# A two-layer transformer kernel: the first attention and the first feed-forward as one block of instructions

## The chip, the cores and the metric

The kernel runs on one core of a Trainium2 chip. The metric is the device time of one execution in microseconds (us). Five instruction streams run beside each other: PE (TensorE, the matmuls; PEld are its weight loads), ACT (ScalarE), DVE (VectorE), POOL (GpSimd) and SP (SyncE, which here issues all DMAs). They wait for each other with semaphores.

## The reference, cut to what matters

Two layers work on x of 4 batches x 512 tokens x 256 features. Layer 0 is a 16-head attention with a linear distance bias, then a feed-forward; layer 1 is a one-head attention, then a gated feed-forward whose weights are looked up in a table of 16 values. Each of the four parts is x = x + gate * part(norm(x) * (1 + scale) + shift). The middle of the kernel computes layer 0's feed-forward:

```python
amp = jax.nn.sigmoid(x @ amp_w + amp_b)
ph = jnp.tanh(x @ ph_w + ph_b) * math.pi
h = (jnp.cos(ph) + jnp.sin(ph)) * amp
for l in range(L):                       # L = 2
    e = h @ ent_w[l] + ent_b[l]          # 256 -> 1024
    ent = e @ ent_pw[l] + ent_pb[l]      # 1024 -> 256
    h = _layer_norm(h + ent, ln3_g[l], ln3_b[l])
    t = jnp.einsum('bsd,pdf->pbsf', h, path_w[l]) + path_b[l][:, None, None, :]
    mod = jnp.cos(phase[l]) + jnp.sin(phase[l])
    interf = jnp.sum(t * mod[:, None, None, :], axis=0)
    h = _layer_norm(h + interf, ln4_g[l], ln4_b[l])
```

## The kernel before, in words

Every float32 value that enters a large matmul is split into two float16 parts, high and low; `split3` (L99) adds three products (high-high, high-low, low-high). The high part is made by ACT, the low part by DVE or POOL.

The program is four blocks of instructions (`with nc.Block()`). All engines meet at the end of a block, and POOL clears semaphores there. Block 1 is attention 0: 64 steps, one for each batch and head, and two more steps that only finish (`run_steps`). In step n PE computes the scores, the next head's q and k, one tile of values, then the output product of head n-2 (L1236) and the context of head n-1 (L1251), which reads probabilities that SP turned with a DMA transpose. In each step DVE also does one group of the decoding of layer 1's looked-up weights (`decode_hot` L1014, `decode_add` L1023); in the two last steps it does four groups. In steps 61 and 62 SP loads the two halves of the tiles entwT and entpw of layer 0.

Block 2 is feed-forward 0, and the start of attention 1. Its weights are first multiplied together: stage weight 0 and 2 are `ent_w @ ent_pw` plus the identity (`stage_w`, L1611, float32 products of 128x256 over eight pieces, on PE), and stage weights 1 and 3 are the modulated `path_w` plus the identity. Each is centred over its columns (`weight` on ACT, L1493, `weight_centre` on DVE), scaled by the gain of the norm before it and split (`weight_hi`, `weight_lo`). Each has a bias row (`stage_row` L1625 on PE, `bias_row` L1510 on ACT, `row_mean` and `row_lo` on DVE); for an even stage this is a sum of eight products of ent_b with entpw and more. `z` (L1597) makes the 4 x 24 products of amp_w and ph_w, ACT applies sigmoid and tanh (`z_act`), DVE wraps the phase (`wrap`), ACT takes the sine, DVE multiplies (`sine_times`), and the result is split (`sine_hi` on ACT, POOL L1460 for one half, `sine_lo` on DVE for the other).

Then comes the stage loop: 16 units u, stage u // 4 of batch u % 4. A unit is four tiles of 128 tokens, each eight matmuls (L1693): six for the split product, and two that add the high and the low part of the bias row, a contraction over one row. DVE takes the statistics of the unit (L1830), POOL the inverse root (L1467), ACT the high part (L1570), DVE the low part (`low`, L1844), and SP turns both (`turn`, L1423), which lets the same batch go into the next stage four units later. In stage 3 DVE makes the gated product in place of the low part (`gated`, L1852). After the loop follow the norm of layer 1 (`ln2`: DVE statistics, POOL inverse root, DVE scaling L286, PE transposes L334, DVE modulation L295, ACT high, POOL low), and the projections of attention 1, two batches at first (L99). The weight wq1 of these projections is split by ACT inside the loop's end and by DVE (L1881) after the norm.

The order on every engine is written out by hand: what stands first in a stream and waits holds up what stands behind it.

Of the kernel before, what the change touches and what calls it, by code (L numbers as in the profile page):

```python
# [24 lines left out]
ds = bass.ds  # L25
# [77 lines left out]
def build(nc, A):  # L103
# [33 lines left out]
    ones16 = new("ones16", [1, P], F16)  # L137
# [113 lines left out]
    class LayerNorm:  # L251
# [4 lines left out]
        def __init__(self, tag, xq, tq, banks, layer, scale, shift):  # L256
            self.xq, self.tq, self.banks = xq, tq, banks
# [31 lines left out]
        def modulate(self, v, b0):  # L289
            for sl in range(2):  # L290
                b = 2 * b0 + sl
                for c in range(KT):
                    v.wait_ge(self.turned, 2 * KT + KT * b + c + 1)
                    v.wait_ge(self.lo, KT * b + c + 1)  # L294
                    v.tensor_scalar(self.tq[sl][:, c, :], self.banks[c][:, :],  # L295
# [30 lines left out]
        def tensor(self, pe, b0):  # L326
            for sl in range(2):
                b = 2 * b0 + sl
                for c in range(KT):
                    pe.wait_ge(self.tmp, KT * b + c + 1)  # L330
                    for t in range(TB):
                        if c == 0:
                            pe.wait_ge(self.xn, b * TB + t + 1)
                        ins = pe.transpose(self.banks[c][:, t * P:(t + 1) * P],  # L334
# [209 lines left out]
    st1 = layout(STAGE)  # L544
    bcol = st1("bcol", [P, 3 * H], F32)
    idx16 = st1("idx16", [P, IDXW], F16)
    osum = st1("osum", [P, TB, D], F32)
    pick = st1("pick", [BROWS, P], F16)
    alibi = [st1(f"alibi{i}", [P, S], F32) for i in range(2)]
    ctx_hi = st1("ctx_hi", [P, S], F16)  # L550
    MODS = st1.pos[0]
# [56 lines left out]
    def run_steps(e, step):  # L608
# [23 lines left out]
        for i in range(2):  # L632
# [4 lines left out]
                                  s_nstat, s_nvar, s_nrstd, s_nxq, s_nturn, s_ntq, s_nhi, s_nlo]  # L637

    with nc.Block() as block:
        @block.sync  # L640
        def _(sp):
# [75 lines left out]
            run_steps(sp, step)  # L717

        @block.gpsimd
        def _(g):  # L720
# [87 lines left out]
            run_steps(g, step)  # L808
            for sem in started:
                g.sem_clear(sem)  # L810

        @block.scalar
        def _(act):
# [81 lines left out]
            run_steps(act, step)  # L895

        @block.vector
        def _(v):
# [134 lines left out]

            def step(n, r, b, m, next_of, out_h, values, boundary, last, **_):
# [66 lines left out]
                if last:  # L1101
                    for r_ in (2 * r, 2 * r + 1):
                        decode_hot(NSTEP + r_, LUTN - 1, r_)
                        decode_add(NSTEP + r_, LUTN - 1, 0, r_)
                        decode_add(NSTEP + r_, LUTN - 1, 1, r_)
# [13 lines left out]
            for i in range(2):  # L1119
                v.wait_ge(s_oread, 2 * (B - 1) + i + 1)  # L1120
                xh = x[:, TB * (B - 1) + 2 * i:TB * (B - 1) + 2 * i + 2, :]
                v.tensor_tensor(xh, xh, osum[:, 2 * i:2 * i + 2, :], ALU.add).then_inc(s_xadd, 1)

        @block.tensor
        def _(pe):
# [42 lines left out]
            for u in first_values:  # L1168
                values_of(bank[first_bank[u]][:, :], 0, u, u * P)

            def step(n, r, b, next_of, ctx_h, out_h, values, bias, out_first, last, **_):
# [54 lines left out]
                if n == 2:  # L1226
                    pe.wait_ge(s_grow, 1)
                if out_h is not None:
# [16 lines left out]
                    ins.then_inc(s_omm, 1)  # L1245
                if ctx_h is not None:
# [10 lines left out]

    for sem in started:
        nc.release_semaphore(sem)

    b2a = layout(BIG)
    entwT.append(b2a("entwT1", [P, EC, D], F32))
    entpw.append(b2a("entpw1", [P, EC, D], F32))
    xq1 = b2a("xq1", [P, TB, D], F32)
    tq1 = b2a("tq1", [P, KT, S], F32)
    wst = [b2a("wst0", [P, KT, D], F32), path[:, 0, 0], b2a("wst1", [P, KT, D], F32), path[:, 1, 0]]
    brows = b2a("brows", [6, D], F32)
    browm = b2a("browm", [6, D], F32)
    wrow = b2a("wrow", [1, D], F32)
    assert b2a.pos[0] <= WV  # L1270
    b2w = layout(WV)
    fT_hi = b2w("fT_hi", [P, B, TB, KT, P], F16)
    fT_lo = b2w("fT_lo", [P, B, TB, KT, P], F16)
    assert b2w.pos[0] <= EXTRA
    b2x = layout(EXTRA + 2 * KT * CHUNK * 4)
    xn_hi = [b2x(f"xn_hi{i}", [P, TB, D], F16) for i in range(2)]
    xn_lo = [b2x(f"xn_lo{i}", [P, TB, D], F16) for i in range(2)]
    assert b2x.pos[0] <= WO
    b2 = layout(WO)
# [1069 lines left out]
```

## Time and profile before

| what | value |
|---|---|
| time, median of 3 runs (lowest to highest) | 979.88 us (979.46 to 980.03) |
| time of the profiled execution, its span | 984.56 us, 982.8 us |
| PE busy, share of the span | 902.3 us, 92% |
| DVE, ACT, POOL busy | 754.3 us (77%), 597.5 us (61%), 639.7 us (65%) |
| granted TensorE clock, mean | 0.964 of full speed |

The page's busy time of an engine counts its instructions, not its waits. The granted clock is 1.0 at full speed and 0.5 at the lower level. "[idle <- X]" behind a row of a timeline is the time for which the engine had nothing to do before the row, and what ended it.

### The profile page before, as it was taken

How to read it: one execution, taken by the hardware profiler on the slowest of the kernel's cores; microseconds unless marked ns; L12 is line 12 of the kernel's file. 1: busy time of each engine (PE TensorE's matmuls, PEld its weight loads, DVE VectorE, ACT ScalarE, POOL GpSimd, SP SyncE). 2: the span in 40 equal slices, each digit the busy share in tenths (PEclk: the TensorE clock that was granted, in tenths of full speed). 3: DMA queues.
4: the chain of work that ended last, by engine and by line, in shares of the span. 5: the costliest groups of instructions: out<-in, count | busy, mean ns of one | idle time of the engine just before them, and what ended most of it. 6: DMA issues, size and time to landing. Idle time of an engine off the chain costs nothing. (4 is left out here: it accounts for less than half of the span.)

```text
span 982.8 us, 16859 instructions
## 1 busy us (share of the span) xinstructions
PE 902.3 (92%) x5465; PEld 521.8 (53%) x5465; DVE 754.3 (77%) x1827; ACT 597.5 (61%) x1396; POOL 639.7 (65%) x802
## 2 busy tenths in 40 slices
PE   6998999999999999999999995997995888969998
PEld 4654556655565655565555653553553444534555
DVE  6778998898898889988988887554879766774322
ACT  4788778768768876787676872473340345524231
POOL 2668889989899998998898893311522523265321
PEclk9899999999999999999999997898997799989999
DMA  9455556434343444434443463200871004320001
GB/s 334 151 125 140 130 112 143 102 74 81 73 78 67 81 81 76 71 75 77 76 78 63 81 130 91 107 1 1 161 127 40 1 1 76 66 53 0 22 21 43
DMA packets 223562, 81.34 MB, mean 83 GB/s; under 512 B 215620, under 2 KB 215800, under 8 KB 222840
## 3 DMA queue, kind: packets, MB, share of 16 engines
q1 hardware_dynamic: 223480, 80.33, 38.0%
q8 instruction: 41, 0.67, 0.3%
q14 instruction: 41, 0.34, 0.1%
HBM read 25.74 MB, written 2.12 MB: 28 GB/s over the span
## 5 line engine op out<-in xcount | busy, mean ns | idle before, releaser
L767 POOL TENSOR_TENSOR parts<-prob,parts 128x512 f16<-128x512 f32 (+3 forms) x256 | 247.0, 984 | 10.5 <-ACT parts L854 0.3
L761 POOL TENSOR_SCALAR prob<-prob,sinv 128x512 f32<-128x512 f32 (+3 forms) x256 | 154.4, 603 | 67.9 <-DVE sinv L1063 47.8
L863 ACT ACTIVATE prob<-prob,smin 128x512 f32<-128x512 f32 (+3 forms) x256 | 140.5, 550 | 49.0 <-DVE smin L1044 48.8
L854 ACT ACTIVATE parts<-prob 128x512 f16<-128x512 f32 (+3 forms) x256 | 119.9, 468 | 57.6 <-POOL prob L761 49.8
L1044 DVE CUSTOM_DVE_ANT_0 prob<-bank,alibi 128x512 f32<-128x512 f32 (+3 forms) x256 | 110.9, 485 | 18.8 <-PE bank L99 11.8
L1251 PE MATMUL bank<-turned,v_hi 128*128 128x128 f16 (+3 forms) x512 | 105.1, 306 | 9.3 <-DMA turned<-parts 8.6
L99 PE MATMUL bank<-hT_hi,wqk_hi 128*128 128x512 f16 x256 | 98.0, 383 | 0.4 <-DVE hT_lo L535 0.3
L99 PE MATMUL bank<-hT_lo,wqk_hi 128*128 128x512 f16 x256 | 98.0, 383 | 0.0
L99 PE MATMUL bank<-hT_hi,wqk_lo 128*128 128x512 f16 x256 | 98.0, 383 | 0.0
L1014 DVE TENSOR_SCALAR onehot<-idx,entry,lutb 128x1072 f16<-128x1072 f16 x120 | 83.2, 734 | 0.1
L99 PE MATMUL bank<-k_hi,q_hi 128*128 128x512 f16 (+3 forms) x256 | 74.3, 303 | 6.3 <-DVE q_lo L973 6.2
L973 DVE SCALAR_TENSOR_TENSOR q_lo<-bank,bcol,q_hi 128x512 f16<-128x512 f32 x64 | 47.8, 748 | 39.9 <-ACT q_hi L831 39.6
L1236 PE MATMUL bank<-wo_hi,ctx_hi 128*128 128x256 f16 x256 | 70.5, 275 | 8.6 <-DVE ctx_lo L1059 5.6
L1251 PE MATMUL bank<-turned,v_lo 128*128 128x128 f16 (+3 forms) x256 | 78.1, 305 | 0.0
L99 PE MATMUL bank<-k_lo,q_hi 128*128 128x512 f16 (+3 forms) x256 | 77.5, 303 | 0.0
L99 PE MATMUL bank<-k_hi,q_lo 128*128 128x512 f16 (+3 forms) x256 | 74.0, 302 | 0.0
L1236 PE MATMUL bank<-wo_hi,ctx_lo 128*128 128x256 f16 x256 | 70.7, 276 | 0.0
L1236 PE MATMUL bank<-wo_lo,ctx_hi 128*128 128x256 f16 x256 | 70.6, 276 | 0.0
L747 POOL TENSOR_TENSOR alibi<-dist,slopes 128x512 f32<-128x512 f32 x64 | 66.3, 1036 | 0.1
L846 ACT ACTIVATE ctx_hi<-bank,bcol 128x512 f16<-128x512 f32 x64 | 43.4, 679 | 29.8 <-PE bank L1251 29.2
L1251 PEld LDWEIGHTS bank<-turned,v_hi 128*128 128x128 f16 x512 | 46.1, 99 | 27.1 <-DMA turned<-parts 14.8
L2168 POOL TENSOR_TENSOR mT_lo<-prod,mT_hi 128x512 f32 (+3 forms) x24 | 27.6, 1155 | 46.7 <-ACT mT_hi L2189 46.7
(298 smaller groups left out, 2376.9 us busy)
## 6 DMA issues: line engine op xcount, KB each, us to landing
turned<-parts SPq DMA_TRANSPOSE x272, 2.9
stage<-in_wqk SPq DMA_DIRECT2D x8, 512.0 KB, 4.2
idx<-in_idx SPq DMA_DIRECT2D x1, 2144.0 KB, 14.8
stage<-in_wv SPq DMA_DIRECT2D x4, 512.0 KB, 6.6
stage<-in_wo SPq DMA_DIRECT2D x4, 512.0 KB, 4.1
gate<-gate_rows SPq DMA_DIRECT2D x4, 512.0 KB, 4.4
wmod<-in_wmod SPq DMA_DIRECT2D x3, 512.0 KB, 8.3
wmod<-in_wmod SPq DMA_DIRECT2D x1, 1536.0 KB, 8.1
```

The source lines that it names most:

```text
L99: ins = pe.matmul(out, a, b, start=(i == 0), stop=(i == len(terms) - 1), **kw)
L747: g.tensor_tensor(alibi[slot][:], dist[:], slopes[:, ds(head, 1)].broadcast_to([P, S]), ALU.mult).then_inc(s_alibi, 1)
L761: g.tensor_scalar(part, part, sinv[:, t:t + 1], PS, ALU.mult, ALU.mult).then_inc(s_norm, 1)
L767: g.tensor_tensor(prob_part(1, t), prob[:, SOFF[t]:SOFF[t] + (t + 1) * P], prob_part(0, t), ALU.subtract).then_inc(s_plo0, 1)
L846: act.activation(ctx_hi[:], ctx_bank[:, :], ACT.Identity, bias=bcol[:, ds(2 * H + out_h, 1)]).then_inc(s_chi, 1)
L854: act.activation(prob_part(0, t), prob[:, SOFF[t]:SOFF[t] + (t + 1) * P], ACT.Copy).then_inc(s_phi0, 1)
L863: act.activation(part, part, ACT.Exp, bias=smin[:, t:t + 1], scale=-1.0, accum_out=ssum[:, t:t + 1]).then_inc(s_exp, 1)
L973: v.scalar_tensor_tensor(q_lo[:], q_bank[:, :], bcol[:, ds(head, 1)], q_hi[:], ALU.add, ALU.subtract).then_inc(s_qlo, 1)
L1014: v.tensor_scalar(out, idx16[:, r * DCHUNK:(r + 1) * DCHUNK], entry[:, ds(m, 1)], lutb[:, 1 + part, ds(m, 1)], ALU.is_equal, ALU.mult).the ...
L1044: v.tensor_tensor_reduce(prob[:, SOFF[t]:SOFF[t] + w], score_out[t], alibi[r % 2][:, S - w:S], 1.0 / (WS * WS), 3e38, ALU.add, ALU.min, sm ...
L1236: ins = pe.matmul(oa[t // 2][:, (t % 2) * D:(t % 2 + 1) * D], ch[:, t * P:(t + 1) * P], wh[:, out_h, :], start=(out_first and t % 2 == 0 a ...
L1251: ins = pe.matmul(ctx_bank[:, j * P:512], vp[:, slot, j, col:col + HD], turned_part(part, j), start=(j == 3 and i == 0), stop=(j == 0 and ...
```

## The change

Block 1 and block 2 become one block; three remain. The streams are written one behind the other, with waits in place of the block's end. In detail:

- PE computes stage weight 0 in pieces in steps 63 to 65 of attention 0, and z(0), z(1) in a row, then the turn of the last batch's tokens, z(2), rows 0 and 1, z(3), stage weight 2. Rows 2 and 3 stand inside the stage loop, before unit 2.
- POOL sums ent_b times entpw beforehand (`ent_products`), so an even bias row has one product in place of eight. It also scales wq1 in six pieces and makes their low parts within units 6 to 12; ACT makes the high parts there.
- The high and the low part of a bias row lie in two rows of one tile; a DMA (`join_row`) brings the low one there. One matmul over two rows replaces two over one.
- DVE's decode groups 2 and 3 stand after wrap(1) and after row_lo(1). The statistics of ln2 stand before those of the last unit; the scaling of ln2 for the first two batches is done by ACT. ln2's transposes use banks 2 and 3 first.
- z_act(3) stands before the only load of the sine table; before there were two more table loads. SP issues the loads of entpw and entwT of layer 1 behind the last transposes of attention.

```diff
+            def stage_w(i, first=0, last=2 * (EC + 1)):
+                l = i // 2
+                if first == 0 and l == 0:
+                    pe.wait_ge(s_ent[0], 64)
+                    pe.wait_ge(s_vlo, VALUE_UNITS)
...
+                for n in range(first, last):
+                    c, kc = n // (EC + 1), n % (EC + 1)
...
+    W_OUT = {NSTEP - 1: (0, 5), NSTEP: (7, 13), NSTEP + 1: (15, 18)}
+    W_CTX = {NSTEP - 1: (5, 7), NSTEP: (13, 15)}
...
+                if n in W_OUT:
+                    stage_w(0, *W_OUT[n])
                 if out_h is not None:
...
+                if n in W_CTX:
+                    stage_w(0, *W_CTX[n])
                 if ctx_h is not None:
...
+            pe.wait_ge(s_alo, 2)
+            pe.wait_ge(s_nlo, piece_done(len(NORMS) - 1, 3))
+            pe.wait_ge(s_masked, 4 * NSTEP)
             z(0)
+            z(1)
...
-            stage_w(0)
-            z(1)
             z(2)
             stage_row(0)
             stage_row(1)
             z(3)
             stage_w(2)
-            stage_row(2)
-            stage_row(3)
             for u in range(NU):
                 st, b = stage_of(u)
+                if u == 2:
+                    stage_row(2)
+                    stage_row(3)
...
-                    terms += [(ones16[:, :], br[:, st, :]) for br in (brow_hi, brow_lo)]
+                    terms.append((ones16[:, :], brow[:, st, :]))
...
-                    terms += [(cols[:, C_ENTB + l * EC + kc:C_ENTB + l * EC + kc + 1], entpw[l][:, kc, :])
-                              for kc in range(EC)]
+                    pe.wait_ge(s_entsum, ENT_OPS * (l + 1))
+                    terms.append((entry[:, 1:2], ent_sum[l]))
```

POOL's new function, called four times (two halves of each layer), and SP's:

```diff
+            def ent_products(l, half):
...
+                g.tensor_tensor(ent4, entpw[l][:, four, :], bias.unsqueeze(2).broadcast_to([P, 4, D]), ALU.mult
+                                ).then_inc(s_entsum, 1)
+                g.tensor_tensor(ent4[:, 0:2, :], ent4[:, 0:2, :], ent4[:, 2:4, :], ALU.add).then_inc(s_entsum, 1)
...
+            def join_row(i):
+                sp.wait_ge(s_rlo, i + 1)
+                sp.dma_start(brow[1:2, i, :], brow_lo[:, i, :]).then_inc(s_brow[i], 16)
+            join_row(0)
+            join_row(1)
+            sp.wait_ge(s_wlo2, 3 * KT)
+            turn(0)
+            join_row(2)
+            join_row(3)
+            for u in range(1, B):
+                turn(u)
```

The order on ACT between attention and the loop, before and after:

```diff
-            weight(1), weight(3), z_act(0), [high part of the last batch], weight(0), z_act(1),
-            weight_hi(1), weight_hi(3), weight_hi(0), z_act(2), bias_row(0), bias_row(1), [Sin table],
-            sine(0), sine(1), sine_hi(0), sine(2), sine_hi(1), [Sigmoid table], z_act(3), [Sin table],
-            sine_hi(2), weight(2), weight_hi(2), sine(3), bias_row(2), bias_row(3), sine_hi(3)
+            [in step 65: weight(1), weight(3), Sigmoid table], weight(0), z_act(0), weight_hi(1),
+            weight_hi(3), z_act(1), weight_hi(0), [high part of the last batch], z_act(2), bias_row(0),
+            bias_row(1), z_act(3), [Sin table], sine(0), sine(1), sine_hi(0), sine(2), sine_hi(1),
+            weight(2), sine(3), sine_hi(2), weight_hi(2), sine_hi(3); bias_row(2), bias_row(3) after unit 0
```

The order on DVE from the last batch's turned tokens to the loop, after: the two weight_centre of stages 1 and 3, the bias rows' modulation, weight_centre(0), weight_lo(1), weight_lo(3), modulation and low part of the last batch, wrap(0), weight_lo(0), wrap(1), decode group 2, wrap(2), row 0 and row 1 (mean and low), decode group 3, wrap(3), sine_times(0), sine_lo(0), sine_times(1), sine_times(2), sine_lo(1), weight_centre(2), sine_times(3), sine_lo(2), weight_lo(2), sine_lo(3). Rows 2 and 3 follow low(0).

## Rows read from the trace of the kernel before

**Rows 1.** Windows: stretch, its length, each engine's busy us, clock, DMA share, GB/s.
```profile
612.00:616.60 4.60, 0.00 (x0) 0.00 (x0) 4.32 (x8) 0.00 (x0) 0.00 (x0) 0.50 0.00 0
616.60:624.50 7.90, 7.83 (x24) 3.02 (x25) 6.92 (x26) 4.94 (x12) 3.93 (x6) 0.65 0.73 263
624.50:643.20 18.70, 18.70 (x94) 12.02 (x93) 9.53 (x17) 9.46 (x20) 4.69 (x6) 1.00 0.08 31
643.20:664.20 21.00, 20.35 (x87) 11.07 (x86) 10.16 (x15) 15.49 (x25) 2.88 (x2) 0.92 0.00 0
664.20:668.60 4.40, 0.01 (x1) 0.00 (x0) 3.75 (x6) 1.50 (x7) 1.15 (x1) 0.75 0.00 0
668.60:678.50 9.90, 9.21 (x30) 2.53 (x30) 1.44 (x4) 3.00 (x7) 0.00 (x0) 0.76 0.00 0
678.50:747.70 69.20, 69.15 (x513) 39.19 (x512) 54.53 (x168) 23.40 (x57) 27.39 (x32) 1.00 0.62 117
747.70:766.20 18.50, 4.33 (x18) 3.04 (x16) 17.68 (x51) 2.52 (x4) 8.20 (x7) 0.61 0.00 1
```

The engines in a row of windows stand in the order PE, PEld, DVE, ACT, POOL.

**Rows 2.** PE's timeline (start us, us, engine, line), attention's end and first z.
```profile
593.96 0.28 PE L1236 MATMUL bank<-wo_hi,ctx_hi 128*128 128x256 f16 x1 [2.13 <-DVE ctx_lo L1059]
...
600.61 0.28 PE L1236 MATMUL bank<-wo_hi,ctx_hi 128*128 128x256 f16 x1 [1.86 <-DVE ctx_lo L1059]
...
609.25 0.40 PE L1236 MATMUL bank<-wo_hi,ctx_hi 128*128 128x256 f16 x1 [1.56 <-DVE ctx_lo L1059]
...
616.67 0.58 PE L99 MATMUL bank<-hT_hi,amph_hi 128*128 128x512 f16 x1 [4.68 <-PEq L639]
```

**Rows 3.** PE's timeline, half a stage weight 0; the eight entry products of rows 0 and 2.
```profile
625.37 3.62 PE L1619 MATMUL bank<-entpw,entwT 128*128 128x256 f32 x16
...
643.18 3.61 PE L1644 MATMUL bank<-entpw,cols 128*1 128x256 f32 x16
...
668.64 5.89 PE L1644 MATMUL bank<-entpw,cols 128*1 128x256 f32 x16 [4.43 <-DVE wst L1745]
```

**Rows 4.** SP's timeline, last entry load; DMA issues of 560:640, median us to landing.
```profile
588.24 0.43 SPq L708 DMA_DIRECT2D entpw<-in_entpw  x1
...
entpw<-in_entpw SPq DMA_DIRECT2D x2, 512.0 KB, 5.1
```

**Rows 5.** DVE's timeline: decode, bias row, sine products; one row of POOL's.
```profile
602.90 1.03 DVE L1014 TENSOR_SCALAR onehot<-idx,entry,lutb 128x1072 f16<-128x1072 f16 x2
603.96 0.72 DVE L1023 TENSOR_TENSOR wdec_hi<-wdec_hi,onehot 128x1072 f16<-128x1072 f16 x1
...
647.85 0.14 DVE L1758 TENSOR_SCALAR rmean<-rsum 1x1 f32<-1x1 f32 x1 [1.89 <-ACT wrow L1515]
649.01 0.41 DVE L1762 SCALAR_TENSOR_TENSOR brow_lo<-wrow,brow_hi 1x256 f16<-1x256 f32 x1 [1.02 <-ACT brow_hi L1519]
...
658.40 2.24 DVE L1778 SCALAR_TENSOR_TENSOR sigm<-tanh,sigm 128x512 f32<-128x512 f32 x2
...
657.92 1.58 POOL L1460 TENSOR_TENSOR hT_lo<-sigm,hT_hi 128x512 f16<-128x512 f32 x1 [0.59 <-ACT hT_hi L1529]
...
680.66 1.27 DVE L1778 SCALAR_TENSOR_TENSOR sigm<-tanh,sigm 128x512 f32<-128x512 f32 x2
```

**Rows 6.** Timelines of POOL and PE after the stage loop.
```profile
767.16 5.08 POOL L1476 TENSOR_TENSOR x<-x,xnq 128x1024 f32<-128x1024 f32 x2
...
766.25 0.61 PE L99 MATMUL bank<-hT_hi,wq_hi 128*128 128x512 f16 x1 [3.68 <-DVE wq_lo L1881]
```

**Rows 7.** PE's timeline in the stage loop, the end of one tile.
```profile
679.31 0.28 PE L1693 MATMUL bank<-brow_hi,ones 1*128 1x256 f16 x1
679.43 0.27 PE L1693 MATMUL bank<-brow_lo,ones 1*128 1x256 f16 x1
679.63 0.28 PE L1693 MATMUL bank<-wst_hi,hT_hi 128*128 128x256 f16 x1
```

**Rows 8.** The tile fT_lo: us from issue to landing of its 12 transposes.
```profile
DMA to landing us min/median/max: 3.0/3.2/5.8
```

More of the change, by code:

```diff
@@ new lines, in build @@
+    assert b2a.pos[0] <= WV
+    ent_sum = [rows[:, l, :] for l in range(LE)]
+    b2w = layout(WV)
+    fT_hi = b2w("fT_hi", [P, B, TB, KT, P], F16)
+    fT_lo = b2w("fT_lo", [P, B, TB, KT, P], F16)
+    assert b2w.pos[0] <= EXTRA
+    b2x = layout(EXTRA + 2 * KT * CHUNK * 4)
+    xn_hi = [b2x(f"xn_hi{i}", [P, TB, D], F16) for i in range(2)]
+    xn_lo = [b2x(f"xn_lo{i}", [P, TB, D], F16) for i in range(2)]
+    assert b2x.pos[0] <= WO
+    b2 = layout(WO)
+    wst_hi = b2("wst_hi", [P, 4, KT, D], F16)
@@ new lines, in _ @@
+            weight(0)
+            z_act(0)
+            weight_hi(1)
+            weight_hi(3)
+            z_act(1)
+            weight_hi(0)
+            for c in range(KT):
+                act.wait_ge(s_ltq, c + 1)
+                act.activation(hT_hi[:, c, last_tokens], tq1[:, c, :], ACT.Copy).then_inc(s_lhi, 1)
+            z_act(2)
+            bias_row(0)
+            bias_row(1)
+            z_act(3)
+            act.preload_act_table(ACT.Sin)
+            sine(0)
+            sine(1)
@@ new lines, in _ @@
+            sine_hi(0)
+            sine(2)
+            sine_hi(1)
+            weight(2)
+            sine(3)
+            sine_hi(2)
+            weight_hi(2)
+            sine_hi(3)
+            for u in range(3 * B):
+                st, b = stage_of(u)
+                act.wait_ge(s_rs, u + 1)
+                if u > 1:
+                    before = u - 2
+                    act.wait_ge(s_fT[before % B], 32 * (before // B + 1))
+                for t in range(TB):
+                    i = b * TB + t
+                    act.activation(xn_hi[u % 2][:, t, :], stage_bank(b, t), ACT.Copy, scale=rstd[:, i:i + 1]
+                                   ).then_inc(s_xh, 1)
+                if u == 0:
+                    bias_row(2)
+                    bias_row(3)
+                if WFIRST <= u < WFIRST + WPIECES:
+                    j = u - WFIRST
+                    act.wait_ge(s_wscaled, j + 1)
+                    act.activation(wq1_piece(wq1_hi, j), wq1_piece(wq1, j), ACT.Copy).then_inc(s_whi3, 1)
@@ new lines, in _ @@
+            v.wait_ge(s_lhi, 2)
+            v.tensor_tensor(hT_lo[:, 1, last_tokens], tq1[:, 1, :], hT_hi[:, 1, last_tokens], ALU.subtract
+                            ).then_inc(s_llo, 1)
+            wrap(0)
+            weight_lo(0)
+            wrap(1)
+            decode_last(2)
+            wrap(2)
+            row_mean(0)
+            row_lo(0)
+            row_mean(1)
+            row_lo(1)
+            decode_last(3)
+            wrap(3)
+            sine_times(0)
+            sine_lo(0)
@@ L1270, in build @@
[L1270 to L1279, printed above, removed]
-    wst_hi = b2("wst_hi", [P, 4, KT, D], F16)
-    wst_lo = b2("wst_lo", [P, 4, KT, D], F16)
```

993 lines of the change are left out of this document (494 added, 499 removed).

## The prediction

> **What bounds the kernel now.** The page comes first: PE is busy 92% of the span, DVE 77%, and the chain that ended last covers a tenth of the span only, so it settles nothing about the middle. I therefore cut the middle into stretches [rows 1] and read each engine's timeline inside them. In the stage loop (678.5 to 747.7 us) PE is busy 69.15 of 69.2 us: PE alone sets the pace. Around it PE does not. From 612.0 to 616.6 it is idle (block end), from 664.2 to 668.6 it is idle, in the 18.5 us after the loop it works 4.33 us, and in the stretches behind such holes the granted clock is 0.50 to 0.76, where 0.5 is the 1.2 GHz level. So three things have a price here: holes at block ends, PE work that stands alone on the path, and slow-clock work behind a hole.
>
> The last attention steps have holes as well: 1.86 us before one output product, 1.56 us before the last, then 4.68 us at the block's end, with the matmuls 0.40 us and longer at the low clock [rows 2].
>
> **Part 1: one block, and the stage weight in the attention's last steps.** stage_w(0) is 32 float32 records and two identity products, twice 3.62 us plus little, about 7.35 us on PE [rows 3]. It goes into five places of steps 63 to 65. The place before the output product of step 63 waits for all four entry loads; the last is issued at 588.24 and lands 5.1 us later, at 593.4 [rows 4], where PE now resumes at 594. So step 63 gets 0.9 to 2.7 us longer (seven matmuls, some slow), step 64 hides its first six behind the 1.86 us hole and a late probability transpose, and step 65 hides three behind 1.56 us. As PE has fewer holes I expect the last output product at the full clock, 1.4 instead of 2.7 us. Sum: the last product ends at about 611.4 instead of 612.0 [rows 2]; bounds 609.3 and 613.
>
> Without the block end z(0) starts at once: 611.4 instead of 616.67, 5.3 us. z(0) took 7.8 us at clock 0.65 [rows 1]; the fast ones take 5.2. PE's own line from 611.4 is then: four z products 20.8, turns 1.0, rows 0 and 1 about 4.0 (the even row loses seven of its eight entry products: 3.61 becomes 0.45 us), stage_w(2) 7.35: 33.2 us, end at 644.6. **By PE alone the stage loop could start 34 us earlier than 678.5.**
>
> **But DVE and ACT now have to keep up.** In the old kernel DVE is busy 4.32 + 6.92 + 9.53 + 10.16 + 3.75 = 34.7 us from 612.0 to 668.6 [rows 1]. Before unit 0 of the new loop it must do that, without sine_times(1), (2), their lows and the centring of weight 2 (6.6 us), and with the two decode groups that moved here. One is 1.03 for the one-hot pair and 0.72 for each of two adds, 2.45 us [rows 5]; 1.9 of the 4.9 lie in the window already, so +3.0. Busy: 31.1 us. Its waits: 0.8 for the inverse root, 0.7 for hT_hi, twice 1.0 in a bias row (mean at 647.85, low at 649.01 after a wait for ACT of 1.02) and 0.5 between them [rows 5], and at the end ACT. z_act(3) now stands behind bias_row(1) on ACT, and bias_row(0) waits for a mean that DVE gives only after wrap(2) and a decode group. After it come z_act(3) 2.6, table load 1.3, sine 1.0, and then sine product, hi and lo about 3 us; DVE covers most of the first 4.9 with decode and wrap(3). I take 6.9 us for all waits. That is 38.0.
>
> GpSimd is now busy under it: ent_products of layer 1 and the gate products. Eight 128x256 slices cost 2.54 us by its two 128x1024 additions in 5.08 us [rows 6], with halves and quarters some 9.5 us a layer, though the first layer lies beside DVE's slack before 611. A sine product on DVE takes 0.63 us beside an idle GpSimd (1.27 for two) and 1.12 beside a busy one (2.24 for two, GpSimd 1.58 us in it) [rows 5]. Bounds of the extra: 0 and 8 us (half of the 15.7 us that GpSimd works under this line). I take 1.2, the nearer end, as many DVE operations here read PSUM or one tile. The 1.12 us row is what the Trainium skill (SBUF — State Buffer, Who interferes with whom) describes: a DVE instruction with two SBUF inputs and a GpSimd one that reads SBUF exclude each other for the whole instruction. By that rule the extra would be near the upper bound; its outcome is rival 2.
>
> **Unit 0 starts at 611.4 + 39.2 = 650.6 us** and not at 644.6: the queue of DVE, not PE, is the new bound; gain 27.9 us.
>
> **Part 2: rows 2 and 3 inside the loop.** Before, rows 2 and 3 took 668.6 to 678.5, 9.9 us, on PE ahead of the loop [rows 1]. Now they stand before unit 2. There ACT gives bias_row(2) only behind unit 0's xn_hi, and DVE the mean behind statistics(1) and low(0). DVE from 650.6: remaining sine products, lows, centre and low of weight 2, 9.5 us; statistics(0) 1.9, inverse root 1.0, xn_hi 1.5, low(0) 1.5, and mean, ACT's two, low, row 3's read 2.1: unit 2 at 668.1. It used to start at 678.55 + 8.64 = 687.2. So of 27.9 us 19.1 are left: this wait is the dearest piece of the change. PE stands idle for some 7 us of it and its clock falls; behind the old 4.43 us hole 16 records took 5.89 instead of 3.61 us [rows 3], so I charge 2.7 us once (bounds 0 and 6).
>
> **Part 3: one bias product for two.** A tile is eight matmuls in 1.08 us; the second bias product starts 0.12 after the first, and the next tile 0.20 after it [rows 7]. Two contraction rows for one at the same 256 columns: 0.96 us, a unit 3.84 for 4.32. Fourteen units: 6.7 us. DVE is busy 54.53 of 69.2 us [rows 1], 3.4 us a unit, so a pace of 3.84 us still holds, with 0.4 us spare in place of 0.9. The joining DMAs are four of 512 bytes each on SP; joins 2 and 3 stand ahead of turn(1), whose data come later than the last low anyway. A turn lands 3.2 us after its issue, 5.8 at worst, in the weight load [rows 8]. Two units (7.7 us) are there for low, issue and landing, 6.2 us normally, 8.8 at worst: at most 1 us lost once. Loop end: 668.1 + 53.8 + 2.7 = 724.6, against 747.7.
>
> **Part 4: the tail.** Between loop and first projection lie 18.5 us, and DVE is busy 17.68 of them [rows 1]; PE's first projection waits for the low part of the weight [rows 6]. That part (2.86) goes to GpSimd inside the loop, the scaling (2.84) to ACT; 12.0 stay. As DVE has two x additions in units 12 and 13 (4.6 us against 3.84) it enters the end 1.4 behind; GpSimd's last low costs 1.2. Sum 14.6, bounds 11 and 18.5; ACT's scaling lies beside DVE's gated units. GpSimd's six scalings and lows in units 6 to 12 lie in its idle time (27.39 busy of 69.2). Projection 0 at 739.2 instead of 766.2: 27.0 us. Behind it nothing changes in order; GpSimd clears nine semaphores more, in the 17 us in which it idles before the next block; cost 0 (if longer, at most 2 us).
>
> **Sum.** The profiled execution lasted 984.56 us (span 982.8), its sum is 957.6. The median of the timed runs is 979.88, 4.7 below; a difference carries over, so 952.9, and I say 952.
>
> **The rivals.** *Rival 1, PE keeps the path* (0.25). If ACT and DVE run ahead, the loop starts at 644.6, unit 2 at about 659.5, no clock is lost, the loop ends at 713.3, projection at 727.6: 38.6 us, 941. For it: DVE is busy only 9.5 of 18.7 us in the z stretch [rows 1]. Against: the moved decode and bias_row(0) before z_act(3).
> *Rival 2, DVE and GpSimd stand in each other's way* (0.15): 8 instead of 1.2 us before the loop, and 1 us in it: 960. For it the 2.24 us row [rows 5]; against, the PSUM operands.
> *Rival 3, the overlap comes to nothing* (0.05): steps 63 and 64 get longer by all of stage_w(0), and the loop starts some 12 us earlier only, of which unit 2 gives half back: with parts 3 and 4 about 967.
> *Rival 4, slower* (0.03): with row waits ahead of unit 2 and only seven matmuls a tile, PE falls to 1.2 GHz and stays there through the loop. At that level matmuls of 256 columns start 0.21 apart, not 0.11, a tile takes 0.9 us more; 56 tiles lose 50 us, the sum is 1003. It turns the sign from 30 slow tiles on. Against: the loop has clock 1.00 and no hole [rows 1].
> *No change* 0.02; the forecast itself has 0.50.
>
> **Range.** 940 takes rival 1 in, 964 takes rival 2 and the spread of the waits (3 us each way). Faster by over 0.2% (2 us, what a measurement can tell here) 0.95, within 0.02, slower 0.03.
>
> **What would show it.** z(0) about 5 us earlier and 5.2 us long; PE idle with DVE as releaser before unit 0; a hole of 5 to 8 us before or inside rows 2 and 3; seven matmuls in 0.96 us; loop 14 units in about 54 us; 14 to 15 us from its end to the projection. Wrong if unit 0 starts by 645 (rival 1), if DVE's two-input rows grow past 1.1 us (rival 2), or if the granted clock in the loop is below 0.9 (rival 4).

## The result: half of the forecast gain, and a clock that sometimes stays low

The changed kernel took 968.0 us (median of 4 runs, 965.27 to 1001.11) against 979.67 before; the ratio is 0.987, 95% interval 0.9842 to 0.9898. Later runs gave 0.9854 (0.9815 to 0.9893) and 0.9889 (0.9851 to 0.9927). So the change gains 11 to 14 us where 28 were forecast; 965 to 968 lies above the range's upper end of 964. In 5 of its 16 executions the changed kernel took 998 to 1004 us with TensorE at a low clock (the two of them that have a trace ran the whole stage loop at half clock), and the ratios leave such executions out. The profile below is of an execution of 965.30 us (the median there is 965.43).

The page's first part, of the changed kernel in the execution of 965.30 us (busy us of each engine, share of the span, instructions):

```profile
PE 887.4 (92%) x5373; PEld 517.7 (54%) x5373; DVE 764.1 (79%) x1817; ACT 598.6 (62%) x1406; POOL 668.2 (69%) x830
```

The windows of the same execution, cut at the same events as [rows 1] (z(0), unit 0, unit 1, unit 2, end of the loop, first projection):

```profile
611.80:656.90 45.10, 34.74 (x154) 17.93 (x153) 39.62 (x66) 21.20 (x38) 22.25 (x18) 0.88 0.04 13
656.90:663.70 6.80, 6.80 (x28) 3.24 (x28) 6.76 (x11) 5.53 (x13) 2.79 (x2) 0.50 0.00 0
663.70:677.00 13.30, 12.01 (x46) 4.35 (x46) 8.60 (x25) 3.98 (x11) 6.26 (x7) 0.63 0.21 39
677.00:733.10 56.10, 54.72 (x391) 33.45 (x391) 46.12 (x146) 20.35 (x53) 27.93 (x37) 0.99 0.71 135
733.10:747.90 14.80, 4.97 (x19) 3.15 (x18) 13.68 (x42) 6.27 (x12) 5.85 (x8) 0.60 0.00 1
```

DVE is busy 39.62 of 45.10 us ahead of unit 0, and PE only 34.74: the forecast had named the right bound. But the stretch is six us longer than it said. This does not hang on the one execution: unit 0 starts 45.1 us after z(0) in the two traced executions near 1000 us as well. Units 0 and 1 run at granted clock 0.50. From unit 2 on PE is the pace again, as before.

Where the time went, by landmarks. The kernel before was run and profiled again (980.65 us, median 980.56); it is the base of the measured gains. The forecast gains stand against the profiled execution of [rows 1 to 7]. "Missed so far" is the one less the other.

| start of | before | before, again | changed | gain forecast | gain measured | missed so far |
|---|---|---|---|---|---|---|
| z(0) | 616.67 | 613.44 | 611.76 | 5.3 | 1.7 | 3.6 |
| unit 0 | 678.55 | 674.68 | 656.89 | 27.9 | 17.8 | 10.1 |
| unit 2 | 687.19 | 683.33 | 676.99 | 19.1 | 6.3 | 12.8 |
| loop's end | 747.7 | 743.61 | 733.14 | 23.1 | 10.5 | 12.6 |
| projection 0 | 766.25 | 762.39 | 747.92 | 27.0 | 14.5 | 12.5 |
| end of execution | 984.56 | 980.65 | 965.30 | 27.0 | 15.4 | 11.6 |

PE's timeline of the kernel before, again: the last output product and z(0).

```profile
606.02 0.28 PE L1236 MATMUL bank<-wo_hi,ctx_hi 128*128 128x256 f16 x1 [1.57 <-DVE ctx_lo L1059]
613.44 0.58 PE L99 MATMUL bank<-hT_hi,amph_hi 128*128 128x512 f16 x1 [5.94 <-PEq L639]
```

The miss arises at three places, 3.6 us by z(0), 6.5 from there to unit 0 and 2.7 up to unit 2, and not behind them. The first is the least certain, as the start of z(0) moves from execution to execution: 611.8 to 614.8 us in six traces whose order of work is the same up to there. Counted from the first score of step 63 it is 24.1 to 25.4 us in these six, 25.1 and 26.6 in the two traces of the kernel before.

PE's timeline of the changed kernel, in the execution of 965.30 us; the bracket is the idle time before the row and what ended it. They answer [rows 2], [rows 6] and [rows 7]:

```profile
609.50 0.28 PE L1851 MATMUL bank<-wo_hi,ctx_hi 128*128 128x256 f16 x1 [3.25 <-DVE ctx_lo L1467]
...
611.76 0.63 PE L99 MATMUL bank<-hT_hi,amph_hi 128*128 128x512 f16 x1
...
656.89 0.37 PE L1959 MATMUL bank<-wst_hi,hT_hi 128*128 128x256 f16 x1 [8.51 <-DVE hT_lo L1592]
...
670.57 0.91 PE L1907 MATMUL bank<-rows,entry 128*1 128x256 f32 x2
...
676.99 0.37 PE L1959 MATMUL bank<-wst_hi,hT_hi 128*128 128x256 f16 x1 [0.65 <-ACT wrow L1216]
...
715.65 0.28 PE L1959 MATMUL bank<-brow,ones 2*128 2x256 f16 x1
715.86 0.28 PE L1959 MATMUL bank<-wst_hi,fT_hi 128*128 128x256 f16 x1
...
747.92 0.59 PE L99 MATMUL bank<-hT_hi,wq_hi 128*128 128x512 f16 x1 [1.24 <-POOL hT_lo L319]
```

Four things are seen. The block's end in front of z(0) is gone, but the last output product waits 3.25 us for ctx_lo on DVE. Unit 0 is released by DVE's hT_lo after 8.51 us. Rows 2 and 3 start at 670.57 when unit 1 is through, so the wait there is PE's own slow work and not DVE's. The first projection no longer waits for DVE's wq_lo.

### The profile page after: what moved, and what is told of

The parts are those of the page before. It is cut to its first block and busy times, and to the rows that moved or that the text cites. A ratio compares the mean times of both kernels' runs of the same rounds, so it can differ in the third digit from the quotient of the medians.

```text
span 999.3 us, 16711 instructions
## 1 busy us (share of the span) xinstructions
PE 927.2 (93%) x5373; PEld 530.3 (53%) x5373; DVE 765.6 (77%) x1817; ACT 598.8 (60%) x1406; POOL 669.0 (67%) x830
## 5 line engine op out<-in xcount | busy, mean ns | idle before, releaser
L968 POOL TENSOR_TENSOR parts<-prob,parts 128x512 f16<-128x512 f32 (+3 forms) x256 | 247.2, 985 | 10.5 <-ACT parts L1152 0.3
L1868 PE MATMUL bank<-turned,v_hi 128*128 128x128 f16 (+3 forms) x512 | 103.0, 301 | 7.8 <-DMA turned<-parts 7.2
L1417 DVE TENSOR_SCALAR onehot<-idx,entry,lutb 128x1072 f16<-128x1072 f16 x120 | 87.9, 773 | 0.0
L1376 DVE SCALAR_TENSOR_TENSOR q_lo<-bank,bcol,q_hi 128x512 f16<-128x512 f32 x64 | 47.9, 748 | 40.0 <-ACT q_hi L1114 39.6
L1064 POOL TENSOR_TENSOR rstd<-vareps,mhalf 128x4 f32<-128x4 f32 x16 | 16.3, 1017 | 72.4 <-DVE vareps L1644 72.4
L1144 ACT ACTIVATE ctx_hi<-bank,bcol 128x512 f16<-128x512 f32 x64 | 43.5, 680 | 26.2 <-PE bank L1868 25.4
## 6 DMA issues: line engine op xcount, KB each, us to landing
idx<-in_idx SPq DMA_DIRECT2D x1, 2144.0 KB, 14.8
```

Source lines behind the costliest of these rows:

```text
L968: g.tensor_tensor(prob_part(1, t), prob[:, SOFF[t]:SOFF[t] + (t + 1) * P], prob_part(0, t), ALU.subtract).then_inc(s_plo0, 1)
L1144: act.activation(ctx_hi[:], ctx_bank[:, :], ACT.Identity, bias=bcol[:, ds(2 * H + out_h, 1)]).then_inc(s_chi, 1)
L1376: v.scalar_tensor_tensor(q_lo[:], q_bank[:, :], bcol[:, ds(head, 1)], q_hi[:], ALU.add, ALU.subtract).then_inc(s_qlo, 1)
L1417: v.tensor_scalar(out, idx16[:, r * DCHUNK:(r + 1) * DCHUNK], entry[:, ds(m, 1)], lutb[:, 1 + part, ds(m, 1)], ALU.is_equal, ALU.mult).the ...
L1868: ins = pe.matmul(ctx_bank[:, j * P:512], vp[:, slot, j, col:col + HD], turned_part(part, j), start=(j == 3 and i == 0), stop=(j == 0 and ...
```

## The experiments

### GpSimd's work beside DVE, left out and moved

What stands beside each other at attention's end, DVE's and then POOL's timeline of the changed kernel:

```profile
597.71 3.51 DVE L1417 TENSOR_SCALAR onehot<-idx,entry,lutb 128x1072 f16<-128x1072 f16 x2
601.25 1.12 DVE L1426 TENSOR_TENSOR wdec_hi<-wdec_hi,onehot 128x1072 f16<-128x1072 f16 x1
602.30 2.40 DVE L1426 TENSOR_TENSOR wdec_lo<-wdec_lo,onehot 128x1072 f16<-128x1072 f16 x1
```

```profile
597.61 1.89 POOL L1021 TENSOR_TENSOR amph<-entpw,cols 128x1024 f32<-128x1024 f32 x1
599.58 1.34 POOL L1024 TENSOR_TENSOR amph<-amph 128x512 f32<-128x512 f32 x1
601.00 0.80 POOL L1027 TENSOR_TENSOR rows<-amph 128x256 f32<-128x256 f32 x1
```

The one-hot pair took 1.03 and an add 0.72 in [rows 5], with GpSimd idle. Here the pair takes 3.51 and the adds 1.12 and 2.40.

**c1_pool_out** leaves out layer 1's ent_products and the gate products, so it computes less than the kernel:

```diff
-            ent_products(1, 0)
+            g.sem_inc(s_entsum, 3)
...
-            ent_products(1, 1)
...                                # and the eight gate products
+            g.memset(gg[:], 1.0).then_inc(s_gg, 2 * B)
```

> Leaves out the products on GpSimd that stand under DVE's work before the loop: the sums of ent_b with entpw of layer 1, and the gate products (a memset stands for them, so the output is not the reference's). Theory 1 (contention): the DVE rows go back to their lengths of before (xq 1.4, wrap 0.7 and 1.2, decode 1.0 for two), unit 0 starts 7 to 9 us earlier, at about 649, the run is 5 to 9 us faster than the changed kernel. Rival (the order of bias_row(0) and z_act(3) sets the start): unit 0 moves by under 3 us.

Measured: 957.75 us once, and 982 to 995 in the three others, whose mean clock is 0.925 to 0.938 (0.974 in the first). One execution is too few to compare times; the stretch from z(0) to unit 0 is the clean reading. Windows of c1:

```profile
611.30:646.30 35.00, 33.92 (x155) 17.93 (x154) 29.52 (x66) 21.31 (x38) 4.23 (x4) 0.95 0.05 16
```

The same 66 DVE instructions are busy 29.52 us, not 39.62, and unit 0 starts 34.9 us after z(0), not 45.1, so 10 us earlier where 7 to 9 were expected. PE is busy 33.92 of 35.00: without GpSimd's products PE is the bound, as rival 1 had it. DVE's rows grouped by form, changed kernel from 612 to 657 (busy us, mean ns of one):

```profile
L1579 DVE TENSOR_SCALAR wrapped<-tanh 128x1024 f32<-128x1024 f32 x4 | 5.5, 1372 | 0.0
L1546 DVE TENSOR_SCALAR xq<-x,mean,rstd 128x256 f32<-128x256 f32 x4 | 4.5, 1171 | 0.8 <-POOL rstd L1039 0.8
```

and c1 from 612 to 647:

```profile
L1573 DVE TENSOR_SCALAR wrapped<-tanh 128x1024 f32<-128x1024 f32 x4 | 3.0, 757 | 0.0
L1540 DVE TENSOR_SCALAR xq<-x,mean,rstd 128x256 f32<-128x256 f32 x4 | 1.4, 410 | 0.8 <-POOL rstd L1039 0.8
```

These read one SBUF tile, not two, and xq stretches most of all rows in this window, 1171 ns for 410. By the same two lists the rows with one SBUF input (xq, wrapped and the one-hot pair) make 6.3 us of the rise of 10.1, and those with two (tanh, wst_lo, the decode adds) 3.7; rows that read PSUM (osum, tq) keep their lengths. The forecast had priced only operations with two inputs. The Trainium skill (SBUF — State Buffer, Who interferes with whom) says that tensor_scalar in a mode that uses both port pairs takes the pair that GpSimd needs, for the whole instruction; the two means above agree, though no run shows the mode itself.

The trace of the kernel before had the sign already. Its DVE rows from 612 to 679, of the same operation and shape, the first with GpSimd at the gate products beside it and the second without:

```profile
L1745 DVE TENSOR_SCALAR path<-path,wmean 128x256 f32<-128x256 f32 x4 | 2.6, 689 | 0.1
L1745 DVE TENSOR_SCALAR wst<-wst,wmean 128x256 f32<-128x256 f32 x4 | 1.2, 350 | 0.1
```

and GpSimd's timeline there:

```profile
621.88 2.96 POOL L1448 TENSOR_TENSOR gg<-gate,rows 128x256 f32<-128x256 f32 x4 [1.98 <-DMA gate<-gate_rows]
```

**d1_pool_moved** keeps all the work, but puts ent_products(1, 0) ahead of the last batch's inverse root, where GpSimd waits 9.2 us, and the gate products into units 0 to 6:

```diff
+            g.wait_ge(s_ent[1], 16)
+            ent_products(1, 0)
             g.wait_ge(s_lvar, 1)
...
+                if u < 8 and u % 2 == 0:
+                    gate_bias(u // 2)
+                if u < 6 and u % 2 == 1:
+                    gate_gain(u // 2 + 1)
```

> The same GpSimd work is kept but moved: the first half of layer 1's entry sums before the inverse root of the last batch, the gate products into units 0 to 6 of the loop. By theory 1 unit 0 starts 4 to 7 us earlier than in the changed kernel, and the time falls by 3 to 7 us, unless the loop, where DVE has 0.4 us a unit to spare, gives it back. By the rival: no change in the start of unit 0.

Measured: ratio 0.982 (0.9782 to 0.9857), 3 to 5 us better than the changed kernel's 0.9854 beside it, by the ratios and by the medians of 960.7 and 965.43; the intervals just touch. Unit 0 starts 38.4 us after z(0), but z(0) itself is 2 us later, also when counted from step 63 (26.9 us for 24.9), since the moved products now stand beside DVE's last decode add (2.40 us for 0.70) and hold up ctx_lo behind it.

### Attention's end

**l1_ent_late** puts layer 0's two ent_products behind the inverse root of the last batch; **n1_all** does that on top of the best order found so far (j1_both, below), and puts those of layer 1 behind the low part of the last batch.

```diff
-            g.wait_ge(s_ent[0], 64)
-            ent_products(0, 0)
-            ent_products(0, 1)
             g.wait_ge(s_lvar, 1)
             g.tensor_tensor(rstd[:, tiles], vareps[:, tiles], mhalf[:, tiles], ALU.pow).then_inc(s_lrstd, 1)
+            g.wait_ge(s_ent[0], 64)
+            ent_products(0, 0)
+            ent_products(0, 1)
```

> Asks why the merge brings z(0) hardly forward. In the changed kernel the last output product waits 3.25 us for DVE's ctx_lo, which stands behind two decode groups on DVE (597.7 to 608.7, 11.0 us, where the kernel before took 1.03 + 2 x 0.72 a group undisturbed, 4.9 for two). Here GpSimd's two ent_products of layer 0 (597.6 to 607.6) stand behind the inverse root of the last batch instead, so GpSimd is idle beside the decode groups. Theory 1 (DVE and GpSimd stretch each other): the two groups take 5 to 7 us, ctx_lo no longer holds the product, and from step 63's score to z(0) it takes 22 to 23 us instead of 24.9. The moved work then stands beside DVE's normalisation and weights, so unit 0 wins at most 2.5 us; total 962 to 965. Theory 2 (the decode groups are slow by themselves, or the context waits for its turned probabilities anyway): 24.9 stays, total 965 to 968.

> j1_both with layer 0's ent_products moved behind the inverse root of the last batch as well, and those of layer 1 behind the low part of the last batch. Theory 1 (DVE beside GpSimd): the 3 us won up to z(0) come on top, less 1 or 2 given back where the moved work now stands beside DVE: 957 to 959. Theory 2 (no gain up to z(0)): 960 to 963.

DVE's timeline of n1, the same decode group and the ctx_lo behind both groups:

```profile
597.21 1.02 DVE L1427 TENSOR_SCALAR onehot<-idx,entry,lutb 128x1072 f16<-128x1072 f16 x2
598.26 0.72 DVE L1436 TENSOR_TENSOR wdec_hi<-wdec_hi,onehot 128x1072 f16<-128x1072 f16 x1
...
604.58 0.75 DVE L1477 SCALAR_TENSOR_TENSOR ctx_lo<-bank,bcol,ctx_hi 128x512 f16<-128x512 f32 x1 [2.53 <-ACT ctx_hi L1155]
```

and PE's:

```profile
605.39 0.28 PE L1860 MATMUL bank<-wo_hi,ctx_hi 128*128 128x256 f16 x1 [0.48 <-DVE ctx_lo L1477]
```

Theory 1 holds for its first half. The decode groups are back at 1.02 and 0.72, and from the first score of step 63 to z(0) it takes 20.3 us (21.4 in l1) instead of 24.9. In the kernel before it took 25.1. So 4 to 5 us of what the forecast expected from the merge are there, and GpSimd's new work at DVE's side eats them in the kernel as changed.

For the total it is no gain. l1 has one execution at full clock, 969.75 us where 962 to 965 were expected, and l2, the same kernel again, has 0.9915 (0.9876 to 0.9954): unit 0 is 51.7 us behind z(0), which loses more than was won. n1 has 0.9838 (0.9775 to 0.9901), j1 0.9806, and its 961.37 us are what theory 2 gave. The work stands beside DVE a little later. Windows from z(0) to unit 0, of n1, and then of p1_ent_rows (below), in which all ent_products and gate products lie there:

```profile
606.70:654.70 48.00, 35.87 (x155) 18.17 (x154) 42.46 (x66) 21.69 (x38) 23.25 (x17) 0.89 0.07 25
```

```profile
610.90:662.60 51.70, 35.22 (x154) 18.07 (x152) 46.18 (x66) 21.58 (x38) 30.97 (x25) 0.88 0.06 23
```

and of j1_both, with the least of it among the kernels that keep all the work:

```profile
615.90:654.90 39.00, 33.39 (x155) 17.85 (x153) 32.84 (x66) 21.70 (x38) 9.59 (x7) 0.94 0.05 14
```

Five kernels, the same 66 DVE instructions: with GpSimd busy 4.2, 9.6, 22.3, 23.3 and 31.0 us, DVE is busy 29.5, 32.8, 39.6, 42.5 and 46.2. That is (46.2 - 29.5) / (31.0 - 4.2) = 0.62 us of DVE for each us of GpSimd, as a mean. What stands beside what counts too: from the third kernel to the fourth DVE grows by 2.9 us and GpSimd by 1.0.

**m1_weight_out** takes part 1 back: stage weight 0 in one piece ahead of z(0).

```diff
-                if n in W_OUT:
-                    stage_w(0, *W_OUT[n])
...
-                if n in W_CTX:
-                    stage_w(0, *W_CTX[n])
...
+            stage_w(0)
             z(0)
```

> Undoes the first part alone: stage weight 0 is no longer computed in pieces within steps 63 to 65, but in one piece ahead of z(0), inside the merged block. Its 18 products take about 7.2 us at full clock. If the pieces in attention are hidden and PE's line to unit 0 decides: z(0) 6 to 7 us later, unit 0 too, total 971 to 973. If the pieces cost attention as much as they take away (theory 2): z(0) later by less than 4 us. If DVE's line decides unit 0 (theory 1): z(0) 5 to 7 us later, but unit 0 later by 3 at most, total 965 to 969.

PE's timeline of m1:

```profile
609.24 0.39 PE L1849 MATMUL bank<-wo_hi,ctx_hi 128*128 128x256 f16 x1 [5.65 <-DVE ctx_lo L1467]
...
611.78 4.43 PE L1776 MATMUL bank<-entpw,entwT 128*128 128x256 f32 x16
...
619.95 0.38 PE L99 MATMUL bank<-hT_hi,amph_hi 128*128 128x512 f16 x1
```

Without the pieces PE only waits longer for ctx_lo, 5.65 for 3.25 us: in attention they are free. z(0) is 8.2 us later and unit 0 4.5 us later. The ratio is 0.991 (0.988 to 0.9941), and the time of the profiled execution 4.1 us above the changed kernel's; the intervals overlap. So neither theory holds whole: 3.7 of the 8.2 us are made up before unit 0, the rest is not. Unit 0 still waits for DVE's hT_lo, and DVE is busy as long as in the changed kernel (39.63 us in the 66 instructions from the last product on), so it waits some 4.5 us more; no run shows for what.

### The bias row

**e1_two_bias** issues the two-row product twice, which adds the bias once too often:

```diff
                     terms.append((ones16[:, :], brow[:, st, :]))
+                    terms.append((ones16[:, :], brow[:, st, :]))
```

> The changed kernel with its bias product issued twice a tile (the bias is added twice, so the output is not the reference's): eight matmuls again. My step: 0.12 us a tile, 56 tiles behind unit 2 at the full clock, 6.7 us, since PE sets the loop's pace: expected 6 to 8 us slower than the changed kernel, a unit 4.32 for 3.84 us. Rival (DVE or the turns set the pace at 3.84 already): under 4 us slower.

PE's timeline of e1, in the loop:

```profile
715.45 0.39 PE L1960 MATMUL bank<-brow,ones 2*128 2x256 f16 x2
715.77 0.28 PE L1960 MATMUL bank<-wst_hi,fT_hi 128*128 128x256 f16 x1
```

Ratio 0.9941 (0.9906 to 0.9975), 5 to 8 us above the changed kernel's three ratios. A tile starts every 1.08 us (715.45, then 716.53), against 0.97 in the changed kernel. 64 tiles x 0.11 are 7.0 us: part 3 is as forecast.

### Rows 2 and 3

**g1_rows_early** puts rows 2 and 3 ahead of unit 1, and ACT's and DVE's part of them ahead of the loop. **j1_both** is d1 and g1.

```diff
-                if u == 2:
+                if u == 1:
                     stage_row(2)
                     stage_row(3)
...
             sine_hi(3)
+            bias_row(2)
+            bias_row(3)
```

> Rows 2 and 3 before unit 1 instead of unit 2; ACT's and DVE's parts of them ahead of unit 0's high part and statistics. My step: the wait before unit 2 is dear since ACT gives the row's read only behind unit 0's xn_hi and DVE its mean behind two statistics. If right, unit 2 starts 2 to 4 us sooner after unit 0 (20.1 us in the changed kernel), and the time falls by as much. If the hole comes from the late unit 0 chain (sine products, statistics) alone: no change.

> The moved GpSimd work and the early rows together. If the two delays are independent the gains add: 3 to 5 us from the first, 2 to 4 from the second, 957 to 961 us. If both are one chain through DVE, the sum is no more than the larger: 960 to 962.

g1: 0.9835 (0.9785 to 0.9885), unit 0 to unit 2 in 17.1 us, not 20.1. j1: 0.9806 (0.9754 to 0.9857), unit 0 39.0 us after z(0), unit 2 17.3 later. The two gains add up in part only. From step 63 to unit 2 d1 saves 6.0 us, g1 2.8 and j1 6.9, since d1 alone already brings unit 0 to unit 2 down to 18.9 us. The total of 960.03 us lies where both expectations have it, so it does not decide.

### PE's pauses filled

**b1_warm** adds 44 products of 128x512 that nothing reads between stage_w(2) and unit 0 of the changed kernel, **k1_both_warm** 22 to j1, **o1_all_warm** 22 to n1.

```diff
             stage_w(2)
+            pe.wait_ge(s_act2, 4 * LASTB)
+            for _ in range(22):
+                pe.matmul(bank[0][:, :], amph_hi[:, 0, 0, 0:P], amph_hi[:, 0, :, :]..., start=True, stop=True)
```

> 44 float16 products of 128x512 into bank 0 (not part of the computation, overwritten by unit 0) stand between stage_w(2) and unit 0, where PE has nothing to do for 10 us: 44 x 0.216 = 9.5 us. If the clock falls because of this hole, unit 0 runs at the full clock: the run is 2 to 8 us faster than the changed kernel's fast executions and none is near 1001. If the clock does not depend on it: same time. If the filler itself is in the way: up to 3 us slower.

> j1_both with 22 more products of 128x512 on PE between stage weight 2 and unit 0, which nothing reads (about 4.7 us). Theory (the first units are slow because PE comes out of a hole at the lower clock): unit 0 at full clock, 3 us less for it, but PE still waits for row 2 ahead of unit 1, so at most 1 us of it is left at unit 2: 959 to 960, same as j1_both. Rival (the clock in the holes sets the time to unit 2): 956 to 957.

> n1_all with the 22 products of k1_both_warm. Theory (what is saved up to z(0) is given back ahead of unit 0, since DVE's and GpSimd's work is only moved): 955 to 958, as k1_both_warm. Rival (the two gains add up): 951 to 954.

b1: 0.9908 (0.987 to 0.9946), no gain where 2 to 8 us were expected, and two of its executions are near 1000. Unit 0 ran at full clock, but then PE waited 4.67 us between rows 2 and 3 and the clock fell again: granted clock 0.71 from 669 to 678 us. k1: 956.16 us, 0.9764 (0.973 to 0.9798); with rows 2 and 3 early the second pause is short, and the windows of its second run (956.85 us), from unit 0 to 2, show clock 1.00:

```profile
654.20:668.30 14.10, 11.74 (x72) 5.66 (x72) 11.43 (x21) 8.81 (x21) 4.10 (x3) 1.00 0.00 1
```

14.1 us in place of 20.1. This was the rival's case for k1, which I had not taken. o1: 964.6 us, 0.9841 (0.9805 to 0.9876), above both of its expectations; what n1 saves ahead of z(0) does not add up with it.

### The executions at the low clock

Windows of the changed kernel in an execution of 1002.58 us, unit 0 to unit 2, and unit 2 to the loop's end:

```profile
658.30:680.70 22.40, 21.11 (x73) 7.85 (x74) 15.39 (x35) 9.51 (x23) 9.06 (x9) 0.50 0.13 24
680.70:776.30 95.60, 95.60 (x392) 46.36 (x392) 50.44 (x156) 20.57 (x53) 27.90 (x37) 0.50 0.37 79
```

PE is busy for all of 95.60 us and its granted clock stays at 0.50, the 1.2 GHz level. In the execution of 965.30 us the same loop took 56.1 us at 0.99. Of some 80 executions of the kernel before, none took between 985 and 1300 us; two stray ones, of 1349 and 2789, have no trace. In c1's traced execution of 986.75 us the loop behind unit 2 took 92.75 us, with clock 0.53 over its last 57.9: there the clock came back near the end.

**l2_again** is l1 again, **p1_ent_rows** is l1 with g1's edit, **q1_ent_warm** l1 with 36 filling products. **k2_again** and **a2_again** are k1 and the changed kernel side by side on one chip.

> The kernel of l1_ent_late again. Three of its four executions ran near 1008 us, with the granted clock at 0.50 through the whole stage loop, where the changed kernel had 1 of 9. If the low clock comes with this order of work, at least half of the executions are near 1008 again; if it strikes each order with the same small chance, at most 1 in 4 is.

> l1_ent_late with bias rows 2 and 3 ahead of unit 1 instead of unit 2 (the edit of g1_rows_early). The kernels with that edit had 1 of 16 executions at the low clock so far, those without 11 of 41. Theory (the pause for rows 2 and 3 amid the first units is what keeps the clock down): at most 1 execution in 4 near 1000, the others at 966 to 970. Rival (chance, or the pause before unit 0): as many near 1000 as l2_again has.

> l1_ent_late with 36 products of 128x512 on PE between stage weight 2 and unit 0, which nothing reads (about 7.8 us at full clock, most of the pause of 18 us there). Theory (the fall of the clock in the pause ahead of unit 0 leads to the low clock in the loop): no execution near 1000, the others at 966 to 970. Rival (the second pause, ahead of unit 2, is enough, as b1_warm suggests with 2 of 5): as many near 1000 as l2_again has.

> k1_both_warm again, on one chip with the changed kernel (a2_again), for a comparison side by side and more executions of both. If its gain over the changed kernel is real (0.9764 against 0.9855 of before, on two chips): 955 to 960 and 5 to 10 us under a2_again. If it was the chip: less than 4 us. By the count of rows 2 and 3 ahead of unit 1 (1 of 26 near 1000, against 21 of 66 with them ahead of unit 2), at most 1 of its executions is near 1000.

> The changed kernel again, beside k2_again. 963 to 969 apart from the executions at the low clock, of which there should be 1 to 5 in 10.

l2 has 8 of 13 executions near 1000 us, as the first of its two readings has it. p1 has none of 5, which fits its theory, and a ratio of 0.9866 (0.9803 to 0.9929). q1 has 5 of 12, which fits its rival, and 0.99 (0.9858 to 0.9942).

Executions of 990 us or more, by kernel:

| rows 2 and 3 ahead of | at 990 us or more | of |
|---|---|---|
| unit 2 | changed 5, b1 2, c1 1, d1 1, e1 0, l1 and l2 11, m1 0, q1 5 | 16, 5, 4, 4, 10, 17, 5, 12 |
| unit 1 | g1 1, j1 0, n1 0, k1 and k2 1, p1 0, o1 0 | 4, 4, 4, 10, 5, 5 |

25 of 73 against 2 of 32; on one chip, l2 8 of 13 and p1 0 of 5. (The counts of 21 of 66 and 11 of 41 in the expectations took in other bounds and fewer runs. c1 is a faster kernel, so the bound of 990 is too high for it: by the mean clock, under 0.94, it has 3 of 4.) This speaks for the order of work: the pause for rows 2 and 3 between units 1 and 2 seems to favour the low clock. It is a count over kernels that differ in other ways too; of pairs on one chip that differ in this place alone there is only l2 and p1, and 0 of 5 beside 8 of 13 comes by chance in 3 of 100 cases. Filling the pause ahead of unit 0 does not prevent it (q1 5 of 12, b1 2 of 5). Some executions lie between: q1 at 976 to 990 us has mean clocks 0.962 to 0.948, where 967 us has 0.973 and 1003 us 0.93. What decides it within one kernel stays open; m1 and e1 with 0 of 15 are not explained.

k2 has 958.27 us, ratio 0.9788 (0.9766 to 0.981), one of 6 executions at 992; a2 0.9889 (0.9851 to 0.9927), 4 of 7 near 1000. Side by side k1's order is 0.0101 x 979 = 9.9 us better, and it leaves out none of the kernel's work. **It is the best version here**: GpSimd's work out of DVE's way, rows 2 and 3 ahead of unit 1, and the pause ahead of unit 0 filled. What the filling adds to j1 is 3.1 us from unit 0 to unit 2 in the traces; in the total the intervals of j1 and k1 overlap.

## Why the prediction was wrong, step by step

**Bounds read rightly.** "the queue of DVE, not PE, is the new bound" holds: unit 0 is released by DVE's hT_lo; c1 shows the PE line (forecast 33.2 us after z(0), there 34.9), and that it takes over once GpSimd's products are away.

**Step 1, up to z(0): 5.3 us forecast, 1.7 gained.** That z(0) started at 611.76 where 611.4 was forecast is an accident of two errors: the profiled execution of before was 3.2 us late at z(0), and the changed kernel lost about as much. The entry load cost what was said (1.42 us, bounds 0.9 and 2.7), but the last product waits 3.25 us for DVE, not less than the old 1.56 (1.6 to 4.1 in the six traces). The sentence that failed is "though the first layer lies beside DVE's slack before 611". DVE's slack there was its wait of 1.56 us for ctx_hi, and the two decode groups ahead of ctx_lo grew from 4.9 to 11.0 us. With GpSimd's work away z(0) is 4.6 us earlier (n1, from step 63).

**Step 2, the stretch to unit 0, was mis-sized: 39.2 us forecast, 45.1 measured.** The busy time of 31.1 us was good, since c1 has 29.5 with GpSimd almost idle. The waits of 6.9 were 45.10 - 39.62 = 5.5. The term that failed is the contention: 1.2 us taken, bounds 0 and 8; it is 39.6 - 29.5 = 10.1, and 8.5 against the forecast's own 31.1, in both cases above the upper bound. I took the nearer end on the ground that "many DVE operations here read PSUM or one tile". That is right of PSUM and wrong of one tile, as the rows of xq above and of path in the kernel before show. GpSimd's work was priced too low as well: the upper bound is half of 15.7 us, and these products took 19.1 (10.3 for layer 1's sums, 8.8 for the gates). The forecast's rival 2 came from the rule of the Trainium skill (SBUF — State Buffer, Who interferes with whom) for a DVE instruction with two SBUF inputs. It pointed to the upper bound, and the runs go that far, but rows with two inputs make only 3.7 of the 10.1 us.

**Step 3, units 0 to 2: 17.5 us forecast, 20.1 measured.** The step that failed is the path. The forecast let DVE end this stretch and charged the clock 2.7 us once, behind it. In fact PE ends it: both units at clock 0.50 (6.83 us each, not 3.86), then the rows, 6.4 us with their waits. With the pause filled and the rows early the stretch is 14.1 us.

**Steps 4 and 5, loop and tail, were right.** Unit 2 to the loop's end: 56.5 forecast (53.8 and 2.7), 56.1 measured, with a wait of 1.38 us for a turned tile where at most 1 was allowed. Tail: 14.6 forecast, 14.8 measured. Part 3's 0.96 us a tile: 0.97.

**The last step held.** The profiled execution of before was 3.9 us later than the one profiled again at unit 0, at unit 2 and at its end, all of it lost ahead of unit 0, and the changed kernel's execution of 965.30 has no such lateness against its median of 965.43. So the 4.7 us did carry over, and the 12 to 13 us missed are those of steps 1 to 3.

**The rivals.** Rival 2 (0.15) was the mechanism: 8 us ahead of the loop, its 960 against 965. Rival 4 (0.03) had the right mechanism, and its 1003 for 998 to 1004 measured is luck: it adds 50 us to a sum that was 12 to 13 too low, and the loop behind unit 2 took 39.5 us more. It was given far too small a chance: it was argued away by the old loop's clock of 1.00 with "no hole", but the new loop has one, which the forecast itself had put ahead of unit 2. Rivals 1 and 3 did not happen.

## What to carry to other kernels

Work moved to an idle GpSimd is not free while DVE sets the pace: here it cost DVE about 0.6 us for each us, so start from that, count one-input tensor_scalar operations in, and look first at what DVE gates on PE. Compare gains landmark by landmark, since an absolute time can agree by accident, as z(0)'s did. And do not place a serial detour through other engines (a bias row) between the first units of a dense loop: here it cost 3 us more than the same rows one unit earlier, and the executions in which PE stayed at the low clock were more frequent with it.

## What the runs showed of the hardware

- A DVE tensor_scalar of 128x256 float32 from SBUF to SBUF takes 0.41 us beside an idle GpSimd and 1.17 beside a busy one, one of 128x1024 0.76 and 1.37.
- GpSimd's own rows stretch too, but less: four gate products of 128x256 took 2.96 us in the kernel before, 4.58 in the changed one, and a single one in d1's loop 0.72.
- TensorE at granted clock 0.50 and busy 95.60 of 95.60 us did not come back to 1.00 within the loop; in other executions of the same kernel it came back in unit 2. In c1 it came back near the loop's end. The price of staying low is about 36 us.
- One product over two contraction rows costs what one over one row does: 0.21 us to the next start (715.65 to 715.86), against 0.20 in [rows 7].
